# DLRM tower with a compressed interaction network: weight loads moved to ScalarE's queue, stores re-placed, last three fields gathered by whole tiles

## The chip, the cores and the metric

One core of a Trainium2 chip runs the whole kernel. The metric is device time in microseconds (us) of one execution. Beside the plain runs there is one profiled execution, with its trace; rows of it are quoted below. Engines are called PE (TensorE, matmul; PEld its weight loads), DVE (VectorE), ACT (ScalarE), POOL (GpSimd) and SP (SyncE, which here only issues DMAs). A "q" behind an engine's name (SPq, ACTq) is its sequencer issuing a DMA. `L403` is line 403 of the kernel before.

## The reference, cut to what matters

For each of 1024 batch rows 39 embedding rows of 16 numbers are looked up. Two interaction layers follow, then a small MLP on both layers' sums and a dense input of 16 numbers.

```python
e = jnp.stack([tbl_0[ids[:, 0]], ..., tbl_38[ids[:, 38]]], axis=1)      # [1024, 39, 16]
for W in (W0, W1):                                                      # W0 [128, 39*39], W1 [128, 128*39]
    inter = (x[:, :, None, :] * e[:, None, :, :]).reshape(B, last * F, D)
    x = jnp.einsum('bid,hi->bhd', inter, W)                             # x is e at first
    outs.append(x.sum(axis=-1))
h = jnp.concatenate([outs[0], outs[1], dense_ctx], axis=1)              # [1024, 272]
h = jnp.maximum(h @ W_top1 + b_top1, 0.0)
h = jnp.maximum(h @ W_top2 + b_top2, 0.0)
y = h @ W_top3
```

## The kernel before

**Tiles and chunks.** The batch is cut into 8 tiles of 128 rows, each tile into 4 chunks of 32, so the loops run over `c` = 0 to 31. A chunk has 512 columns (32 batch rows by 16 numbers).

**The way of a chunk.** (1) POOL gathers its embedding rows from the tables in HBM with indirect DMAs of 128 rows each (L403): ten gathers (`GATHERS`) hold the 39 fields and one row of ones, four fields (`PACK`) by 32 batch rows in each. The first gather holds the last three fields, 36 to 38, and the row of ones. In chunks 1 to 16 the 16 fields with the smallest tables (8 in chunks 9 to 12) are not gathered but computed by PE from one-hot codes, so these chunks have six (or eight) gathers. Eight chunks' gathers can be outstanding (`EMB_SLOTS`). (2) SP stores what was gathered to a DRAM buffer `scratch` (`store`, two DMAs, L310: all rows, and a second copy of 20 of them). For the computed fields ACT does so for four chunks at once (`store_small`, four DMAs, L442). (3) SP loads from `scratch` what the products need, with fields on partitions: `load` (six DMAs, L286, after waiting for the stores, `wait_for_rows`), `load_back` (four DMAs, L286) and `load_turned` (four DMAs, L301). (4) DVE multiplies pairs of fields (`multiply`, seven products in three steps n = 0, 1, 2, L565; n = 0 needs `load`, the others `load_back`) and prepares the operand of the second layer (`turn`, `diagonal`). (5) PE multiplies the pairs with W0 (`sum_pairs`, six groups g = 0 to 5 of four matmuls, each of two passes, L730) and the squares (L738); ACT copies the result (`copy_x1`, L449). (6) PE multiplies it with the embeddings (`gram_chunk`, L751), ACT copies that (`copy_gram`, L459). After each tile PE multiplies with W1 (`second_layer`, 39 matmuls, L766) and runs the MLP.

**Order.** Every engine's order is written out by hand, with semaphores between. DVE works one chunk ahead of PE: during chunk c it makes the one-hot codes of chunk c (`one_hots`, L612, where `AMID` names a group of four computed fields) and the products of chunk c + 1. PE multiplies the one-hot codes with the tables (`small_group`, L716) inside chunk c, after group g = 4 in chunk 0 and after g = 2 in later chunks (`LOOKED_UP_AT`); DVE sums them (`sum_group`). ACT's `store_small(1)` stands at the start of its chunk 4, after `copy_x1(3)` and ahead of `copy_gram(2)` and `copy_gram(3)`; `load(5)` waits for it.

**SP's queue** holds, for each chunk: `load(c)`, `load_back(c)`, `load_turned(c)` and, from chunk 1 to 23, `store(c + 1)` at a place that `STORED_AFTER` gives: 1 between `load` and `load_back`, 2 after `load_back`, 3 after `load_turned`. A missing entry is 1. SP also issues the loads of W1, eight pieces of 4 or 5 fields (`load_w1`, L342): three after chunk 0, one each after chunks 1, 2 and 3, two after chunk 4; and four DMAs of MLP weights after chunk 5 (`load_mlp`, L346). W1 is needed first in chunk 4, the MLP weights in chunk 6.

Of the kernel before, what the change touches and what calls it, by code (L numbers as in the profile page):

```python
# [6 lines left out]
I32 = mybir.dt.int32  # L7
# [44 lines left out]
S_ROWS = AGAIN_AT + AGAIN * PACK  # L52
STORES = 2


# [80 lines left out]

def build(nc, ids, ids_small, first_rows, table, small, depth, consts, w0a, w0b, w0_squares, w1, dense, wt1, wtd, wtd_strips, b1, wt2, b2, wt3, out):
    first_slot = [sum(depth[0:f]) for f in range(SMALL + 1)]
# [3 lines left out]
    with ExitStack() as ctx:  # L142
        def sb(name, shape, dt=F32):
            return ctx.enter_context(nc.sbuf_tensor(name, shape, dt))
# [4 lines left out]
        def sem(name):  # L149
            return ctx.enter_context(nc.semaphore(name))  # L150
# [59 lines left out]
        def x1_block(q):  # L210
# [58 lines left out]

        gathers = {c: GATHERS if span_of(c) is None else GATHERS - LOOKED_UP[span_of(c)] // PACK for c in range(ALL)}  # L270
        counted = {c: gathers[c] - (FIRST_PART if c == 0 else 0) for c in range(ALL)}
        gathers_before = {c: (gathered[c % EMB_SLOTS], 16 * sum(counted[x] for x in range(c % EMB_SLOTS, c + 1, EMB_SLOTS)))
                          for c in range(ALL)}
        stored_before = [(stored[c % 2], 16 * (STORES * (c // 2 + 1) + (c % 2 == 0))) for c in range(ALL)]

# [12 lines left out]
        def wait_for_rows(eng, c):  # L288
            h = span_of(c)
            eng.wait_ge(*stored_before[c])  # L290
            if h is not None:
                eng.wait_ge(small_stored, 16 * CHUNKS * (h + 1))
            if c >= SLOTS:
                eng.wait_ge(pairs_done, 3 * (c - SLOTS + 1))
# [12 lines left out]
        def _(sp):  # L307
# [31 lines left out]

            def load_w1(n):  # L340
                part = slice(n * FIELDS // W1_PIECES, (n + 1) * FIELDS // W1_PIECES)
                sp.dma_start(w1_sb[:, part, :], w1[:, part, :]).then_inc(w1_loaded, 16)  # L342

            def load_mlp():
                for dst, src in ((wt1_sb[:], wt1), (wt2_sb[:], wt2), (b2_sb[:], b2), (wt3_sb[:], wt3)):
                    sp.dma_start(dst, src).then_inc(mlp_loaded, 16)  # L346

            for dst, src in ((ids_sb[:], ids), (first_sb[:], first_rows)):
                sp.dma_start(dst, src).then_inc(ids_loaded, 16)
# [37 lines left out]
        @block.gpsimd  # L387
        def _(pool):
            def add_first(lo, hi):
                nc.gpsimd.tensor_tensor(rows_sb[:, lo:hi, :], ids_sb[:, lo:hi, :],  # L390
                                        first_sb[:, None, :].to_broadcast([P, hi - lo, GATHERS]),
                                        ALU.add).then_inc(rows_ready, 1)

            pool.wait_ge(ids_loaded, 32)
            add_first(0, 1)
            for c in range(ALL):
                e = c % EMB_SLOTS
                if c >= EMB_SLOTS:
                    pool.wait_ge(*stored_before[c - EMB_SLOTS])
                for g in range(gathers[c]):  # L400
                    if g == 0 and c <= 1:
                        pool.wait_ge(rows_ready, c + 1)
                    pool.indirect_dma_start(  # L403
                        out=emb[:, e, g, :], out_offset=None, in_=table,
                        in_offset=bass.IndirectOffsetOnAxis(ap=rows_sb[:, c, g:g + 1], axis=0),
                    ).then_inc(first_gathered if c == 0 and g < FIRST_PART else gathered[e], 16)
                    if c == 0 and g == 0:
                        add_first(1, ALL)

        @block.scalar  # L410
        def _(act):
# [277 lines left out]
        def _(pe):  # L689
# [290 lines left out]
```

## Time and profile before

| | us |
|---|---|
| median of 3 runs | 402.72 |
| lowest and highest | 401.92, 406.94 |
| the profiled execution's own time | 400.59 |
| its span, first to last instruction | 398.8 |
| PE busy in it | 370.3 (93%) |
| POOL busy | 270.9 (68%) |
| DVE busy | 221.9 (56%) |
| ACT busy | 90.4 (23%) |
| bytes moved by DMA | 51.83 MB |

The profiled execution takes 1.8 us more than its span, and the median lies 2.1 us above it. Busy shares are means over stages with different limits: the first 60 us, in which data come in, are not like the rest.

### The profile page before, as it was taken

The page shows a single profiled execution, that of the slowest core. Times are in us where ns is not written, and L with a number is a line of the kernel's source. Part 1 is how long each engine was busy: PE and PEld are TensorE (multiplying, and loading weights), DVE is VectorE, ACT ScalarE, POOL GpSimd, SP SyncE. Part 2 cuts the span into 40 slices and gives each one's busy share as a digit, 9 for nine tenths or more (in the row PEclk, how much of TensorE's full clock was granted, in tenths as well). Part 3 has the DMA queues.
Part 4 walks back from the last instruction along what each step waited for, and adds up shares of the span by engine and source line. Part 5 has one row for each costly group of instructions (what it writes and reads, how often), then busy time and mean ns, then how long its engine had stood idle before and what let it go on. Part 6 is the DMA issues. An engine that isn't in the chain of part 4 may idle for free.

```text
span 398.8 us, 10323 instructions
## 1 busy us (share of the span) xinstructions
PE 370.3 (93%) x4272; PEld 352.0 (88%) x4272; DVE 221.9 (56%) x409; ACT 90.4 (23%) x224; POOL 270.9 (68%) x270
## 2 busy tenths in 40 slices
PE   1749589999999999999999999999999999999987
PEld 1429479999899999999999999999999999999986
DVE  4967597817887967553556346552755153524300
ACT  6240003220232202230223022220422042203312
POOL 5777777777777777777777777777777777740000
PEclk9999669999999999999999999999999999999999
DMA  7367778859787771567776546545544554344000
GB/s 239 45 150 179 175 191 184 165 126 231 173 188 169 167 179 17 117 161 162 170 153 154 125 124 139 112 91 138 127 87 81 128 135 88 70 124 122 9 2 0
DMA packets 104077, 51.83 MB, mean 130 GB/s; under 512 B 73696, under 2 KB 86496, under 8 KB 104000
## 3 DMA queue, kind: packets, MB, share of 16 engines
q1 hardware_dynamic: 87772, 48.02, 47.8%
q0 software_dynamic: 8448, 2.18, 6.9%
q10 hardware_dynamic: 7812, 1.00, 1.6%
q8 instruction: 33, 0.54, 0.6%
q14 instruction: 12, 0.10, 0.1%
HBM read 47.20 MB, written 3.95 MB: 128 GB/s over the span
## 4 chain that ended last, share of the span: by engine, by line
PE 66%; SPq 11%; DMA 9%; DVE 5%; POOL 5%; issue 4%; ACTq 1%; ACT 0%; DVEq 0%
PE x_ps L730 32%; PE misc_ps L766 15%; PE gram_ps L751 6%; SPq L286 6%; POOL emb L403 4%; PE x_ps L738 4%; PE misc_ps L782 3%; DMA scratch<-emb 2%; DVE hot L612 2%; DMA turn_in<-scratch 2%; SPq L310 2%; SPq L301 2%; DVE pairs L565 2%; DMA emb<-table_dram,rows_sb 2%; DMA scratch<-small_emb 2%
## 5 line engine op out<-in xcount | busy, mean ns | idle before, releaser
L403 POOL DMA_INDIRECT emb<-table_dram,rows_sb x264 | 269.7, 1022 | 80.4 <-issue 79.8
L565 DVE TENSOR_TENSOR pairs<-items 127x512 f32<-127x512 f32 x224 | 141.9, 686 | 130.6 <-PE x_ps L738 66.0
L730 PE MATMUL x_ps<-w,pairs 127*128 127x128 f32 x1536 | 194.9, 284 | 8.8 <-DVE pairs L565 8.8
L730 PEld LDWEIGHTS x_ps<-w,pairs 127*128 127x128 f32 x1536 | 183.5, 197 | 12.0 <-DVE pairs L565 5.2
L766 PE MATMUL misc_ps<-gram,w_sb 128*128 128x128 f32 x624 | 71.2, 275 | 1.1 <-DVE gram L635 1.1
L766 PEld LDWEIGHTS misc_ps<-gram,w_sb 128*128 128x128 f32 x624 | 70.3, 192 | 1.3 <-issue 1.2
L459 ACT COPY gram<-gram_ps 128x320 f32<-128x320 f32 x126 | 45.5, 454 | 43.1 <-PE misc_ps L775 23.8
L449 ACT COPY x_sb<-x_ps 128x512 f32<-128x512 f32 x32 | 18.7, 585 | 148.5 <-PE x_ps L738 128.2
L612 DVE TENSOR_TENSOR hot<-ids_f,row_numbers 125x1280 bf16<-125x1280 f16 (+1 forms) x56 | 39.1, 757 | 0.0
L751 PE MATMUL gram_ps<-spread_e,x_sb 32*128 32x80 f32 x1024 | 36.3, 278 | 0.7 <-ACT x_sb L449 0.7
L751 PEld LDWEIGHTS gram_ps<-spread_e,x_sb 32*128 32x128 f32 x1024 | 31.5, 186 | 4.6 <-ACT x_sb L449 0.9
L716 PEld LDWEIGHTS hot_bank<-small_parts,hot 125*128 125x128 bf16 x432 | 14.8, 100 | 11.5 <-DVE hot L612 4.0
L716 PE MATMUL hot_bank<-small_parts,hot 125*128 125x48 bf16 x432 | 17.0, 190 | 7.7 <-DVE hot L612 7.1
L738 PE MATMUL x_ps<-ws,pairs 64*128 64x128 f32 (+1 forms) x256 | 22.9, 298 | 0.0
L464 ACT COPY z_sb<-misc_ps 128x128 f32<-128x128 f32 x8 | 2.1, 266 | 85.8 <-PE misc_ps L766 85.8
L738 PEld LDWEIGHTS x_ps<-ws,pairs 64*128 64x128 f32 (+1 forms) x256 | 16.8, 186 | 3.9 <-issue 0.2
L583 DVE TENSOR_TENSOR spread_e<-turned,consts_sb 128x256 f32<-128x256 f32 x64 | 18.3, 325 | 0.0
L575 DVE STREAM_TRANSPOSE turned<-turn_in 128x256 f32<-128x256 f32 x32 | 14.0, 437 | 3.7 <-DMA turn_in<-scratch 3.7
L782 PE MATMUL misc_ps<-hid,wt_sb 128*128 128x128 f32 x112 | 13.7, 275 | 0.0
L782 PEld LDWEIGHTS misc_ps<-hid,wt_sb 128*128 128x128 f32 x112 | 13.1, 192 | 0.0
L775 PE MATMUL misc_ps<-z_sb,wt_sb 128*128 128x128 f32 x56 | 10.8, 275 | 0.0
L774 PE MATMUL misc_ps<-gram,wt_sb 128*128 128x128 f32 x56 | 10.8, 275 | 0.0
(42 smaller groups left out, 98.8 us busy)
## 6 DMA issues: line engine op xcount, KB each, us to landing
items<-scratch SPq DMA_DIRECT2D x158, 144.0 KB
items<-scratch SPq DMA_DIRECT2D x125, 72.0 KB
emb<-table_dram,rows_sb POOLq DMA_INDIRECT x264
turn_in<-scratch SPq DMA_DIRECT2D x128, 32.0 KB
w_sb<-w_dram SPq DMA_DIRECT2D x7, 320.0 KB
scratch<-emb SPq DMA_DIRECT2D x32, 40.0 KB
scratch<-emb SPq DMA_DIRECT2D x15, 80.0 KB
ids_f<-ids_scratch SPq DMA_DIRECT2D x2, 512.0 KB, 6.2
```

The source lines that it names most:

```text
L286: eng.dma_start(dst, bass.AP(scratch.tensor, at + row * COLS, steps)).then_inc(done[slot], 16)
L403: pool.indirect_dma_start(out=emb[:, e, g, :], out_offset=None, in_=table, in_offset=bass.IndirectOffsetOnAxis(ap=rows_sb[:, c, g:g + 1], ...
L449: nc.scalar.copy(x1_sb[:, c % 2].rearrange("p (u q) i -> p u (q i)", u=2), x1_ps[:].rearrange("p (u n) -> p u n", u=2)[:, :, 0:2 * H]).the ...
L459: nc.scalar.copy(dst[:, :, r], gram_ps[r][:, 0:gram_cols].rearrange("p (q j b) -> p q j b", j=J, b=SB)).then_inc(done, 1)
L565: last = nc.vector.tensor_tensor(by_block(pairs[0:QUADS, buf, at + x, :]), by_strip(items[0:QUADS, slot, FACTOR[n], :]), by_strip(items[0: ...
L612: nc.vector.tensor_tensor(hot[0:SP, at % HOTS, 0:depth[f], :], ids_f16[0:SP, id_slot(n), x:x + 1, :].to_broadcast([SP, depth[f], P]), row_ ...
L716: mm = nc.tensor.matmul(hot_ps(n)[:, at:at + PARTS * WIDTH], hot[0:SP, (n * GROUP + x) % HOTS, m, :], small_parts[0:SP, first_slot[f] + m, ...
L730: mm = nc.tensor.matmul(x1_block(q), pairs[0:QUADS, c % 2, 1 + g, q * P:(q + 1) * P], w0[0:QUADS, g, :], start=(g == 0 and q % 2 == 0), st ...
L738: mm = nc.tensor.matmul(x1_block(q), pairs[rows, c % 2, 0, q * P:(q + 1) * P], ws[rows, :], start=False, stop=(c + 1 < ALL), skip_group_ch ...
L751: mm = nc.tensor.matmul(gram_ps[r][:, q * J * SB:(q + 1) * J * SB], x1_sb[rows, c % 2, q, :], spread_e[rows, c % SPREADS, q].rearrange("p ...
L766: mm = nc.tensor.matmul(misc_ps[:, 0:P], w1_sb[:, n, :], gram[:, j, :], start=(n == 0), stop=(n == FIELDS - 1))
L782: mm = nc.tensor.matmul(misc_ps[:, m * P:(m + 1) * P], wt2_sb[:, n, m * P:(m + 1) * P], hid1[:, n, :], start=(n == 0), stop=(n == M1 - 1))
```

## The change

1. **W1 and MLP weights are issued by ACT** in place of SP: pieces 0 to 3 of W1 after `store_small(0)`, ahead of chunk 0's copy, pieces 4 and 5 after `copy_x1(0)`, 6 and 7 after `copy_x1(1)`; the four MLP loads after `copy_x1(3)`, which puts them ahead of `store_small(1)`.
2. **Stores on SP**: `STORED_AFTER` is 2 for chunks 1, 3, 4 and 5 and 1 for all others. So `store(3)` moves ahead of `load_back(2)`, `store(5)` ahead of `load_turned(4)`, `store(6)` behind `load_back(5)`.
3. **One-hot matmuls** of chunks 1 to 3 stand after g = 4, where they stood after g = 2.
4. **The last three fields** are gathered from chunk 8 on for a whole tile: three gathers of 128 batch rows each (one for each field) ahead of the tile's first chunk, and the first gather of each chunk falls away. That is 18 gathers more and 24 fewer. SP stores them by one small DMA more in each of chunks 8 to 31. The row of ones of these chunks is written by one DMA after chunk 4. POOL adds the tables' first rows to the new indices by one operation at chunk 4.

```diff
-STORED_AFTER = {1: 2, 2: 2, 3: 2, 4: 3}
+STORED_AFTER = {1: 2, 3: 2, 4: 2, 5: 2}
...
-W1_AFTER = {0: range(0, 3), 1: range(3, 4), 2: range(4, 5), 3: range(5, 6), 4: range(6, 8)}
-MLP_AFTER = 5
+W1_FIRST = 4
+W1_AFTER = {0: range(4, 6), 1: range(6, 8)}
+MLP_AFTER = 3
...
             def store(c):
...
+                else:
+                    k, x = divmod(c - WHOLE_FROM, CHUNKS)
+                    sp.wait_ge(whole_gathered[k], 16 * LAST)
+                    sp.dma_start(scratch[c, 0:LAST * COLS].rearrange("(f b d) -> b f d", b=CB, d=WIDTH),
+                                 whole_emb[x * CB:(x + 1) * CB, k]).then_inc(stored[c % 2], 16)
+                    sp.wait_ge(*gathers_before[c])
+                    store_part(c, 1, gathers[c], CIRCLE_AT)
                     store_part(c, 1, 1 + AGAIN, AGAIN_AT)
...
-                for n in W1_AFTER.get(c, ()):
-                    load_w1(n)
-                if c == MLP_AFTER:
-                    load_mlp()
+                if c == EARLY:
+                    sp.dma_start(scratch[WHOLE_FROM:ALL, FILL * COLS:(FILL + 1) * COLS],
+                                 bass.AP(ones.tensor, 0, [[0, ALL - WHOLE_FROM], [1, COLS]])).then_inc(ones_stored, 16)
...
+                if c >= WHOLE_FROM and c % CHUNKS == 0:
+                    k = (c - WHOLE_FROM) // CHUNKS
+                    for f in range(LAST):
+                        pool.indirect_dma_start(
+                            out=whole_emb[:, k, f, :], out_offset=None, in_=table,
+                            in_offset=bass.IndirectOffsetOnAxis(ap=whole_ids[:, k, f:f + 1], axis=0),
+                        ).then_inc(whole_gathered[k], 16)
+                for g in range(1 if c >= WHOLE_FROM else 0, gathers[c]):
...
             store_small(0)
+            for n in range(W1_FIRST):
+                load_w1(n)
             for c in range(ALL):
...
                 copy_x1(c)
+                for n in W1_AFTER.get(c, ()):
+                    load_w1(n)
+                if c == MLP_AFTER:
+                    load_mlp()
...
-                    if g in LOOKED_UP_AT[c == 0][0:len(AMID.get(c, ()))]:
-                        small_group(AMID[c][LOOKED_UP_AT[c == 0].index(g)])
+                    if g in LOOKED_UP_AT[c <= EARLY][0:len(AMID.get(c, ()))]:
+                        small_group(AMID[c][LOOKED_UP_AT[c <= EARLY].index(g)])
```

(`WHOLE_FROM` is 8, `EARLY` 4, `LAST` 3; `load_w1` and `load_mlp` are the same functions with ACT as the issuing engine.)

The SP queue between chunk 0's last loads (`turn_in`, `ids_f`) and chunk 1's first, before:

```order
L301 DMA turn_in<-scratch 32x2x128 x4
L336 DMA ids_f<-ids_scratch 128x2048
L342 DMA w_sb<-w_dram 128x512
L342 DMA w_sb<-w_dram 128x640 x2
L310 DMA scratch<-emb 128x6x16
L310 DMA scratch<-emb 128x5x16
L286 DMA items<-scratch 36x1024
```

and now:

```order
L314 DMA turn_in<-scratch 32x2x128 x4
L357 DMA ids_f<-ids_scratch 128x2048
L323 DMA scratch<-emb 128x6x16
L323 DMA scratch<-emb 128x5x16
L297 DMA items<-scratch 36x1024
```

The three pieces of W1 (`w_sb`) no longer stand ahead of chunk 1's store (`scratch<-emb`) in this queue.

The ACT queue from `copy_x1(1)` to the copies of chunks 2 and 3 (`gram<-gram_ps`), before (`scratch<-small_emb` is `store_small(1)`):

```order
L459 COPY gram<-gram_ps 128x4x40x2 x4
L449 COPY x_sb<-x_ps 128x512
L459 COPY gram<-gram_ps 128x4x40x2 x4
L449 COPY x_sb<-x_ps 128x512
L442 DMA scratch<-small_emb 32x16x16 x4
L459 COPY gram<-gram_ps 128x4x40x2 x8
```

and now:

```order
L472 DMA w_sb<-w_dram 128x640 x2
L492 COPY gram<-gram_ps 128x4x40x2 x4
L482 COPY x_sb<-x_ps 128x512
L492 COPY gram<-gram_ps 128x4x40x2 x4
L482 COPY x_sb<-x_ps 128x512
L476 DMA wt_sb<-wt_dram 128x1024 x2
L476 DMA b_sb<-b_dram 128x2
L476 DMA wt_sb<-wt_dram 128x2
L467 DMA scratch<-small_emb 32x16x16 x4
L492 COPY gram<-gram_ps 128x4x40x2 x8
```

The four MLP loads (`wt_sb`, `b_sb`) now stand between chunk 3's copy and both the store and the eight copies that PE waits for in chunk 4.

PE in chunk 1, before (`x_ps<-w,pairs` are the pair groups, `hot_bank` the one-hot matmuls):

```order
L730 MATMUL x_ps<-w,pairs 128x128 x12
L716 MATMUL hot_bank<-small_parts,hot 128x48 x40
L730 MATMUL x_ps<-w,pairs 128x128 x12
L738 MATMUL x_ps<-ws,pairs 128x128 x4
L751 MATMUL gram_ps<-spread_e,x_sb 128x80 x16
```

and now:

```order
L769 MATMUL x_ps<-w,pairs 128x128 x20
L755 MATMUL hot_bank<-small_parts,hot 128x48 x40
L769 MATMUL x_ps<-w,pairs 128x128 x4
L777 MATMUL x_ps<-ws,pairs 128x128 x4
L790 MATMUL gram_ps<-spread_e,x_sb 128x80 x16
```

Two groups of pairs moved ahead of the one-hot matmuls, and so ahead of the wait for DVE's one-hot codes.

## Rows read from the trace of the kernel before

**Rows 1.** The page, busy time, share and instructions of each engine.
```profile
PE 370.3 (93%) x4272; PEld 352.0 (88%) x4272; DVE 221.9 (56%) x409; ACT 90.4 (23%) x224; POOL 270.9 (68%) x270
```

**Rows 2.** Busy time by stretch, with granted clock, DMA share, GB/s.
```profile
core 0: us, PE busy (x) PEld busy (x) DVE busy (x) ACT busy (x) POOL busy (x), PEclk, DMA share, GB/s
...
42.00:44.00 2.00, 0.00 (x0) 0.00 (x0) 1.29 (x2) 0.00 (x0) 1.70 (x2) 0.50 0.91 208
54.00:56.00 2.00, 2.00 (x11) 2.00 (x11) 1.61 (x3) 0.00 (x0) 1.56 (x2) 0.50 0.53 130
...
150.00:200.00 50.00, 50.00 (x564) 48.59 (x564) 27.76 (x54) 11.52 (x30) 38.26 (x39) 1.00 0.57 127
```

**Rows 3.** Timeline of PE, 0 to 100 us: start, length, what, [idle before, releaser].
```profile
44.03 2.08 PE L730 MATMUL x_ps<-w,pairs 127*128 127x128 f32 x8 [4.12 <-DVE pairs L565]
51.01 0.41 PE L716 MATMUL hot_bank<-small_parts,hot 125*128 125x48 bf16 x10 [1.47 <-DVE hot L612]
...
53.58 5.42 PE L730 MATMUL x_ps<-w,pairs 127*128 127x128 f32 x24
...
72.94 0.37 PE L716 MATMUL hot_bank<-small_parts,hot 125*128 125x48 bf16 x8 [0.27 <-DVE hot L612]
...
81.48 1.13 PE L751 MATMUL gram_ps<-spread_e,x_sb 32*128 32x80 f32 x32
...
93.98 2.84 PE L730 MATMUL x_ps<-w,pairs 127*128 127x128 f32 x24
```

**Rows 4.** Timeline of SP's queue, 26 to 92 us.
```profile
26.65 1.38 SPq L342 DMA_DIRECT2D w_sb<-w_dram  x3
32.23 0.96 SPq L310 DMA_DIRECT2D scratch<-emb  x2
37.16 4.35 SPq L286 DMA_DIRECT2D items<-scratch  x10
...
46.14 4.33 SPq L286 DMA_DIRECT2D items<-scratch  x10
...
54.37 1.41 SPq L342 DMA_DIRECT2D w_sb<-w_dram  x1
55.90 4.67 SPq L286 DMA_DIRECT2D items<-scratch  x10
...
89.33 0.90 SPq L346 DMA_DIRECT2D wt_sb<-wt_dram  x2
```

**Rows 5.** Waits of SP's queue, 13 to 62 us: total, times, longest.
```profile
SPq L292 <- DMA scratch<-small_emb: 3.2, 1, 3.2
```

**Rows 6.** DMA queues, 28 to 33 us: packets, MB, share (q1 SP, q10 ACT).
```profile
q1 hardware_dynamic: 672, 1.26, 91.0%
q10 hardware_dynamic: 893, 0.09, 15.8%
```

**Rows 7.** Timeline of DVE, 10 to 400 us.
```profile
42.69 1.29 DVE L565 TENSOR_TENSOR pairs<-items 127x512 f32<-127x512 f32 x2 [4.90 <-DMA items<-scratch]
...
92.58 1.85 DVE L565 TENSOR_TENSOR pairs<-items 127x512 f32<-127x512 f32 x3
...
367.44 1.29 DVE L565 TENSOR_TENSOR pairs<-items 127x512 f32<-127x512 f32 x2 [4.03 <-DMA items<-scratch]
```

**Rows 8.** Timeline of ACT, 0 to 110 us.
```profile
26.37 4.92 ACTq L442 DMA_DIRECT2D scratch<-small_emb  x4
...
76.80 1.93 ACTq L442 DMA_DIRECT2D scratch<-small_emb  x4
78.77 1.43 ACT L459 COPY gram<-gram_ps 128x320 f32<-128x320 f32 x4 [1.39 <-PE gram_ps L751]
```

**Rows 9.** Waits of PE, 62 to 140 us: total, times, longest.
```profile
PE hot_bank L716 <- DVE hot L612: 1.0, 4, 0.3
```

**Rows 10.** The costliest groups, POOL: count, busy and mean ns, idle before.
```profile
L403 POOL DMA_INDIRECT emb<-table_dram,rows_sb x264 | 269.7, 1022 | 80.4 <-issue 79.8 <-DMA scratch<-emb 0.3 <-POOL rows_sb L390 0.3
```

**Rows 11.** Timeline of POOL, 0 to 110 us: the addition to the indices.
```profile
5.38 0.81 POOL L390 TENSOR_TENSOR rows_sb<-ids_sb,first_sb 128x310 int32<-128x310 int32 x1
```

**Rows 12.** The chain that ended last, 300 to 399 us: start, length, what.
```profile
368.86 1.09 PE x_ps L730 x8
```

More of the change, by code:

```diff
@@ L30 @@
 GATHERS = -(-FIELDS // PACK)
+WHOLE = 2
+WHOLE_TILES = TILES - WHOLE
+WHOLE_FROM = WHOLE * CHUNKS
+ID_COLS = ALL * GATHERS
 MEMBERS = 4
@@ L53 @@
 STORES = 2
+STORES_OF = [STORES + (c == 0 or c >= WHOLE_FROM) for c in range(ALL)]
 A, B, C, T = (0, 1, 4, 14), (0, 2, 9, 17), (0, 5, 16), 6
@@ L134, with build @@
 C_ALL = C_NUMBERS + sum(DEPTHS)
-def build(nc, ids, ids_small, first_rows, table, small, depth, consts, w0a, w0b, w0_squares, w1, dense, wt1, wtd, wtd_strips, b1, wt2, b2, wt3, out):
+def build(nc, ids, ids_small, first_rows, ones, table, small, depth, consts, w0a, w0b, w0_squares, w1, dense, wt1, wtd, wtd_strips, b1, wt2, b2, wt3, out):
     first_slot = [sum(depth[0:f]) for f in range(SMALL + 1)]
@@ L236, in build @@
         first_gathered = sem("first_gathered")
+        whole_gathered = [sem(f"whole_gathered{x}") for x in range(WHOLE_TILES)]
+        ones_stored = sem("ones_stored")
         stored = [sem("stored0"), sem("stored1")]
@@ L270, in build @@
         gathers = {c: GATHERS if span_of(c) is None else GATHERS - LOOKED_UP[span_of(c)] // PACK for c in range(ALL)}
-        counted = {c: gathers[c] - (FIRST_PART if c == 0 else 0) for c in range(ALL)}
+        counted = {c: gathers[c] - (FIRST_PART if c == 0 else 1 if c >= WHOLE_FROM else 0) for c in range(ALL)}
         gathers_before = {c: (gathered[c % EMB_SLOTS], 16 * sum(counted[x] for x in range(c % EMB_SLOTS, c + 1, EMB_SLOTS)))
                           for c in range(ALL)}
-        stored_before = [(stored[c % 2], 16 * (STORES * (c // 2 + 1) + (c % 2 == 0))) for c in range(ALL)]
+        stored_before = [(stored[c % 2], 16 * sum(STORES_OF[c % 2:c + 1:2])) for c in range(ALL)]
         block = ctx.enter_context(nc.Block())
@@ L292, in wait_for_rows @@
                 eng.wait_ge(small_stored, 16 * CHUNKS * (h + 1))
+            if c == WHOLE_FROM:
+                eng.wait_ge(ones_stored, 16)
             if c >= SLOTS:
@@ L338, in load_ids @@
                                      [[0, P], [1, LOOKED_UP[h] * P]])).then_inc(ids_back[h], 16)
[L340 to L348, printed above, removed]
+            for dst, src in ((ids_all[:], ids), (first_sb[:], first_rows)):
                 sp.dma_start(dst, src).then_inc(ids_loaded, 16)
@@ L399, in _ @@
                     pool.wait_ge(*stored_before[c - EMB_SLOTS])
-                for g in range(gathers[c]):
+                if c == EARLY:
+                    nc.gpsimd.tensor_tensor(whole_ids, whole_ids,
+                                            first_sb[:, None, GATHERS:].to_broadcast([P, WHOLE_TILES, LAST]),
+                                            ALU.add).then_inc(rows_ready, 1)
+                if c == WHOLE_FROM:
+                    pool.wait_ge(rows_ready, 3)
+                if c >= WHOLE_FROM and c % CHUNKS == 0:
[6 more added lines that the diff above has]
+                for g in range(1 if c >= WHOLE_FROM else 0, gathers[c]):
                     if g == 0 and c <= 1:
@@ L443, in store_small, with load_w1, load_mlp @@
                                   small_emb[x * CB:(x + 1) * CB, h, skipped:SMALL, :]).then_inc(small_stored, 16)
+            def load_w1(n):
+                part = slice(n * FIELDS // W1_PIECES, (n + 1) * FIELDS // W1_PIECES)
+                act.dma_start(w1_sb[:, part, :], w1[:, part, :]).then_inc(w1_loaded, 16)
+            def load_mlp():
+                for dst, src in ((wt1_sb[:], wt1), (wt2_sb[:], wt2), (b2_sb[:], b2), (wt3_sb[:], wt3)):
+                    act.dma_start(dst, src).then_inc(mlp_loaded, 16)
             def copy_x1(c):
@@ L949 @@
     arrays = {
-        "ids": ids[:, gathered].reshape(ALL, CB, GATHERS, PACK).transpose(3, 1, 0, 2).reshape(P, ALL, GATHERS),
+        "ids": np.concatenate([ids[:, gathered].reshape(ALL, CB, GATHERS, PACK).transpose(3, 1, 0, 2).reshape(P, ID_COLS),
+                               ids[WHOLE * P:, CIRCLE:FIELDS].reshape(WHOLE_TILES, P, LAST).transpose(1, 0, 2).reshape(P, -1)],
+                              axis=1),
         "ids_small": ids_small,
-        "first_rows": np.repeat(first[gathered].reshape(GATHERS, PACK).T, CB, axis=0),
+        "first_rows": np.concatenate([np.repeat(first[gathered].reshape(GATHERS, PACK).T, CB, axis=0),
+                                      np.repeat(first[None, CIRCLE:FIELDS], P, axis=0)], axis=1),
+        "ones": np.ones((1, COLS), np.float32),
         "table": np.concatenate([x[f"tbl_{f}"] for f in order] + [ones]),
@@ L974 @@
     out = nc.dram_tensor("y_dram", (P, TILES), F32, kind="ExternalOutput").ap()
-    build(nc, *[aps[n] for n in ("ids", "ids_small", "first_rows", "table", "small")], depth,
+    build(nc, *[aps[n] for n in ("ids", "ids_small", "first_rows", "ones", "table", "small")], depth,
           *[aps[n] for n in ("consts", "w0a", "w0b", "w0_squares", "w1", "dense",
```

17 lines of the change are left out of this document (10 added, 7 removed).

## The prediction

> **What bounds the kernel now.** I read the page first: PE is busy for 370.3 of 398.8 us [rows 1], so about 28 us is all that PE can win without doing less. The table by stretches shows where they are. From 150 to 200 us PE is busy for 50.00 of 50 us at a granted clock of 1.00; from 42 to 44 us it does nothing, and from 54 to 56 us it is busy at 0.50, the lower level of 1.2 GHz [rows 2]. So the middle is bound by PE, and the loss is at the front. PE's timeline names it: chunk 1 starts at 44.03 after 4.12 us of idleness that DVE's products end, then 1.47 us pass for DVE's one-hot codes, then 24 matmuls take 5.42 us, which take 2.84 us at 93.98 [rows 3]. DVE itself had waited 4.90 us for chunk 1's data [rows 7]. SP's queue shows why: it issues three pieces of W1 at 26.65, can issue chunk 1's store only at 32.23, when its gathers have landed, and starts chunk 1's load at 37.16 [rows 4]; the last thing it waited for there was `store_small(0)`, for 3.2 us [rows 5]. Meanwhile the DMA engines are full: from 28 to 33 us SP's queue alone moves 1.26 MB with 91% of their time [rows 6].
>
> The end counts too. DVE's first product of chunk 31 is done at 367.44 + 1.29 = 368.73 after a wait for data [rows 7], and PE takes up that chunk at 368.86 [rows 12]: 0.13 us of slack. POOL needs (269.7 + 79.8) / 264 = 1.32 us for each gather and waits for others for 0.6 us in all [rows 10], so its gathers run at their own pace from start to end. **Whatever is won at the front is lost again at chunk 31 unless gathers come sooner.**
>
> **The change part by part**, against the profiled execution (span 398.8, own time 400.59, which is 2.13 below the median of 402.72).
>
> *A. W1 out of SP's queue, chunk 1.* The three pieces are 128 x (512 + 640 + 640) numbers of 4 bytes, 0.92 MB. At 1.26 MB in 5 us [rows 6] they fill the engines for 3.6 us ahead of chunk 1's gathers, stores and load. Upper bound: all of it, 3.6 us, still less than PE's 4.12. Lower bound: nothing, as ACT issues four pieces (1.25 MB) once `store_small(0)` is issued, by 26.37 + 4.92 = 31.29 [rows 8], and these meet chunk 1's store on the same engines. They can no longer stand ahead of that store in its own queue, nor ahead of `store_small(0)` in ACT's. I take 2.5, nearer to the upper end, because the wait that came last was `store_small(0)` [rows 5], which is now ahead of all W1.
>
> The Trainium skill (DMA: Bandwidth & Descriptors, "Issuing engines are not separate DMA queues") states that DMAs of different issuing engines run on the same 16 engines and interleave, so that a second issuer saves only issue time. In rows 6 the two queues' shares add up to over 100%, which agrees with sharing. By that rule A would be 0, as SP's 1.38 us of issue lie beside the wait for gathers; that is a rival below.
>
> *B. One-hot matmuls after g = 4, chunk 1.* PE's wait of 1.47 us [rows 3] falls beside two more groups of pairs: +1.5. The half clock is counted at nothing: the idle gap shrinks from 4.12 to about 1.6 us, but PE still waits for DVE within chunk 1, so it may fall again. If it stays up, the 24 matmuls alone give 5.42 - 2.84 = 2.6 more. Bounds 0 and 4.1. PE at the end of chunk 1: A + B = 4.0 earlier.
>
> *C. Loads of chunks 2 and 3.* This lasts only if data keep up. SP starts loads at 37.16, 46.14 and 55.90 [rows 4], steps of 9.0 and 9.8 us. The first step stays: `store(2)` keeps its place. In the second `store(3)` moves ahead of four of ten issues of 4.33 us, 1.7 us, and the piece of W1 of 1.41 us leaves, which the store's landing then covers: I take 1.8 (bounds 0 and 3.1). Against it, pieces 4 and 5 come near 40 us, earlier than before, 0.66 MB or 2.6 us of engine time; I charge 0.5, as the engines were not full there (share 0.91 and 0.53 in two stretches, [rows 2]). DVE's chain at chunk 3: 2.5 - 0.5 + 1.8 = 3.8. PE waited 0.27 us for it at 72.94 [rows 3]; the wait now comes after two more groups, so PE's 4.0 can pass. **At the end of chunk 3: 4.0.**
>
> *D. Four MLP loads on ACT after `copy_x1(3)`.* Four issues of `store_small(1)` took 1.93 us [rows 8], so four more cost 1.9. Behind them wait `store_small(1)` and `copy_gram(2)`, which ended at 78.77 + 1.43 = 80.20 [rows 8]; PE's `gram_chunk(3)`, which waits for it, began at 81.48 [rows 3]. Slack 1.28, so PE waits 0.6. Bounds: 0, and 3.6 if four issues take 4.92 us as at 26.37. `load(5)` waits for `store_small(1)`, whose packets now follow 1.05 MB in ACT's queue: 4.2 us at the rate of rows 6. Slack there: chunk 5's last products were done at 92.58 + 1.85 = 94.43 [rows 7] and needed after three groups, 93.98 + 2.84 = 96.82 [rows 3], so 2.4; `store(6)` behind `load_back(5)` gives two issues, about 1.0 (0.96 for the two at 32.23), and PE's own wait 0.6. That is 4.0 against 4.2: no charge, but no cover left. **-0.6.**
>
> *E. MLP loads out of SP's queue.* Four issues of 0.45 us [rows 4] no longer stand ahead of `load(6)`. PE's four short waits for one-hot codes from 62 to 140 us are 1.0 in all [rows 9]; I take 0.4 (bounds 0 and 1.0).
>
> *F. Gathers.* 24 fewer and 18 more: six fewer, 6 x 1.32 = 7.9 us. The added operation is at most the 0.81 us of the like one on 310 columns [rows 11]. So chunk 31's rows come 7.1 us sooner, and with the 0.13 of slack PE may be 7.2 us earlier there. By itself this gives nothing; it is the lid on A to E. SP's extra store per chunk, about 0.5 us by those of rows 4, stands ahead of the wait for gathers in late chunks and is covered by it. A tile's first chunk pays three gathers and saves one, so its rows come 2.6 us later than the shift of the tile before it; in chunk 8 POOL has that time: it has 58 gathers ahead of it, which end near 58 x 1.32 = 77 us, when PE has not started chunk 5 (93.98).
>
> Sum: 4.0 - 0.6 + 0.4 = 3.8, under the lid. Span 395.0, execution 396.8, and by the same difference a median of **398.9**.
>
> **The rivals.**
> 1. *The lid.* A comes in full and the clock stays up in chunk 1, so the front gives 7 or more, and the last chunk's gathers end it: 402.7 - 7.2 = 395.5. For it: the 2.6 us of slow matmuls. Against: DVE paces chunks 1 to 3.
> 2. *Same bytes, same engines.* A is 0. PE wins 1.5 in chunk 1, DVE's chain 1.8 - 0.5 = 1.3, so 1.3 - 0.6 + 0.4 = 1.1: 401.6. For it: 91% in rows 6, and one piece more than before near 31 us. Against: the queue order.
> 3. *The end does not move.* If chunk 31 waits for landing DMAs and not for POOL, part 4 relieves nothing and all gain ends there: 402.6. Against: POOL's steady 1.32 us.
> 4. *Slower: ACT's queue in chunk 4.* MLP issues stall as at 26.37 (4.92 us): PE loses 3.6 at `gram_chunk(3)`, and `store_small(1)` lands 4.9 + 4.2 = 9.1 later, 9.1 - 4.0 - 3.0 (the loss just taken, less the 0.6 in the slack) = 2.1 more in chunk 5, whose 24 matmuls then run at half clock, 2.6. With rival 2's front of 1.3 and E's 0.4 that is 6.6 slower: 409.3. It decides as soon as ACT's stall exceeds the front's gain by its 4.0 us of slack in chunk 5. Against: the engines are quieter there.
>
> **How the numbers follow.** Forecast 0.54 (its own range 396.5 to 400.9), the lid 0.16, same bytes 0.17, the end 0.05, slower 0.08. The range 394.8 to 404.0 takes in rivals 2 and 3, most of the lid, and the lower part of rival 4; it leaves out about 0.15. Two per cent is about what a measurement of this kernel can tell from no change: that is below 394.7 or above 410.8. Only the far side of the lid is below, 0.10; the far side of rival 4 is above, 0.03; the rest, 0.87, is within.
>
> **What would show it.** Right: chunk 1's load starts near 34.7, PE's gap ahead of chunk 1 is under 2 us, the one-hot wait in chunk 1 is gone, loads 2 and 3 are 8 us apart, a wait of about 0.6 us stands before `gram_chunk(3)`, POOL ends about 7 us sooner, and chunk 31 is ready 2 to 4 us ahead of PE. Wrong: a first load still near 37 (rival 2), PE waiting for chunk 31 (the lid or rival 3), an idle PE in chunk 5 (rival 4), or new waits around chunk 8, where the whole-tile gathers come in.

## The result, and the profile after

| | before | after |
|---|---|---|
| median of 10 runs each, taken side by side | 403.27 | 407.73 |
| lowest and highest | 400.33, 408.46 | 405.26, 410.94 |
| ratio, 95% interval | 1 | 1.0129 [1.0083, 1.0176] |
| profiled execution, own time | 400.59 | 406.07 |
| its span | 398.8 | 404.2 |
| start of `second_layer(0)` on PE | 85.17 | 90.05 |
| from there to the end of the span | 313.6 | 314.1 |

The changed kernel is slower by 1.3%, some 5 us. That is within 2%, but outside the predicted range and on the other side of no change. The ratios here and below leave out slow executions, over 1.5% above the fastest of their kernel, while the medians hold all, so a ratio is not the quotient of two medians. The last two lines of the table tell where to look: the profiled execution lost 4.9 of its 5.4 us before PE began the first tile's second layer.

PE's timeline of the changed kernel, 28 to 92 us (start, length, what, idle time before and what ended it):

```profile
31.52 7.20 PE L769 MATMUL x_ps<-w,pairs 127*128 127x128 f32 x40 [5.63 <-DVE pairs L604]
...
46.15 2.07 PE L769 MATMUL x_ps<-w,pairs 127*128 127x128 f32 x8 [4.79 <-DVE pairs L604]
50.53 5.39 PE L769 MATMUL x_ps<-w,pairs 127*128 127x128 f32 x32 [2.31 <-DVE pairs L604]
...
59.03 1.13 PE L790 MATMUL gram_ps<-spread_e,x_sb 32*128 32x80 f32 x32
...
71.77 2.05 PE L769 MATMUL x_ps<-w,pairs 127*128 127x128 f32 x16 [1.40 <-DVE pairs L604]
74.97 2.05 PE L769 MATMUL x_ps<-w,pairs 127*128 127x128 f32 x16 [1.15 <-DVE pairs L604]
...
84.50 1.16 PE L769 MATMUL x_ps<-w,pairs 127*128 127x128 f32 x8 [0.66 <-DVE pairs L604]
86.36 1.13 PE L790 MATMUL gram_ps<-spread_e,x_sb 32*128 32x80 f32 x32 [0.70 <-ACT gram L492]
```

Chunk 1 begins at 46.15 after 4.79 us of idleness, where it had begun at 44.03 after 4.12 [rows 3]; a wait of 2.31 us follows inside it, and chunk 3 waits twice, 1.40 and 1.15. All of these end with DVE's products. PE's waits on DVE's products add up to:

```profile
PE x_ps L769 <- DVE pairs L604: 15.9, 6, 5.6
```

In the kernel before the same line of the view read 8.8 us in 3 waits. DVE was late because its loads were. SP's queue after:

```profile
32.94 0.96 SPq L323 DMA_DIRECT2D scratch<-emb  x2
38.67 4.34 SPq L297 DMA_DIRECT2D items<-scratch  x10
43.05 1.33 SPq L323 DMA_DIRECT2D scratch<-emb  x2
...
50.02 2.79 SPq L297 DMA_DIRECT2D items<-scratch  x6
...
59.04 5.15 SPq L297 DMA_DIRECT2D items<-scratch  x10
64.25 1.13 SPq L323 DMA_DIRECT2D scratch<-emb  x2
...
71.25 4.33 SPq L297 DMA_DIRECT2D items<-scratch  x10
```

The loads of chunks 1 to 3 come at 38.67, 50.02 and 59.04, against 37.16, 46.14 and 55.90 [rows 4], and chunk 4's at 71.25 against 65.62. The row to read is the one above each load: `store(2)` is issued at 43.05, and the load that waits for it starts 7.0 us later; before, 41.56 to 46.14, 4.6 us. `store(4)` takes 64.25 to 71.25, 7.0 us; before, 5.0. The chain that ended last names the same two waits, behind that for `store(1)`:

```profile
33.36 5.29 DMA scratch<-emb
...
43.48 6.51 DMA scratch<-emb
...
64.69 6.55 DMA scratch<-emb
```

And ACT's queue shows what was issued at those moments:

```profile
28.64 4.13 ACTq L472 DMA_DIRECT2D w_sb<-w_dram  x4
41.43 0.86 ACTq L472 DMA_DIRECT2D w_sb<-w_dram  x2
59.18 0.82 ACTq L472 DMA_DIRECT2D w_sb<-w_dram  x2
...
79.97 1.02 ACTq L476 DMA_DIRECT2D wt_sb<-wt_dram  x2
81.02 0.46 ACTq L476 DMA_DIRECT2D b_sb<-b_dram  x1
81.51 0.45 ACTq L476 DMA_DIRECT2D wt_sb<-wt_dram  x1
82.61 2.14 ACTq L467 DMA_DIRECT2D scratch<-small_emb  x4
84.80 1.42 ACT L492 COPY gram<-gram_ps 128x320 f32<-128x320 f32 x4 [4.25 <-issue]
```

Two pieces of W1, 0.66 MB, enter ACT's queue at 41.43, 1.6 us ahead of `store(2)`, and two more at 59.18, 5.1 us ahead of `store(4)`. When the first pair came, SP's queue was still issuing chunk 1's loads (38.67 to 43.01), which stand ahead of `store(2)`. The DMA queues of the changed kernel from 43 to 46 us, packets, MB and share of the 16 engines' time (q1 is SP's, q10 ACT's):

```profile
q1 hardware_dynamic: 133, 0.22, 27.6%
q10 hardware_dynamic: 204, 0.47, 55.0%
```

then from 46 to 49 us:

```profile
q1 hardware_dynamic: 1843, 0.43, 73.7%
q10 hardware_dynamic: 74, 0.16, 14.2%
```

and in the kernel before from 43 to 46 us:

```profile
q1 hardware_dynamic: 1710, 0.41, 75.1%
```

A store of chunk 2 is 128 x 11 rows of 16 numbers, by estimate some 1400 packets of 64 bytes. From 43 to 46 us SP's queue got through only 133 packets, and they hold 1.7 KB each (0.22 MB / 133): these are still the loads of chunk 1, while W1 had 55.0% of the engines' time. The small packets followed from 46 us, when most of W1 was through, and then as fast as three microseconds earlier in the kernel before (1843 packets against 1710). So here the store came late because the loads ahead of it in its queue were late. DVE's second pair of products says the same, as it needs `load_back(1)`, the last of these loads; first before, then changed:

```profile
45.12 1.35 DVE L565 TENSOR_TENSOR pairs<-items 127x512 f32<-127x512 f32 x2 [1.14 <-DMA items<-scratch]
```

```profile
49.18 1.29 DVE L604 TENSOR_TENSOR pairs<-items 127x512 f32<-127x512 f32 x2 [3.09 <-DMA items<-scratch]
```

The last of these loads was issued by 41.51 and 43.01; DVE could use it 3.6 and 6.2 us later. From that wait comes the one of 2.31 us of PE inside chunk 1.

The end of the kernel did what part 4 was to do. POOL's last gather, and DVE's products of chunk 31 with PE's first matmuls on them:

```profile
348.23 0.95 POOL L428 DMA_INDIRECT emb<-table_dram,ids_all  x1 [0.31 <-issue]
```

```profile
368.81 2.49 DVE L604 TENSOR_TENSOR pairs<-items 127x512 f32<-127x512 f32 x4
```

```profile
374.27 1.16 PE L769 MATMUL x_ps<-w,pairs 127*128 127x128 f32 x8
```

POOL's gathers end at 349.2, where they had ended at 354.3, and DVE has made all four of these products 3.0 us before PE takes them up (368.81 + 2.49 = 371.30).

### The profile page after: what moved, and what is told of

It reads as the page before. It is cut to its first block, busy times and chain, and to the rows that moved or that the text cites. A ratio compares the mean times of both kernels' runs of the same rounds, so it can differ in the third digit from the quotient of the medians.

```text
span 404.2 us, 10345 instructions
## 1 busy us (share of the span) xinstructions
PE 369.0 (91%) x4272; PEld 350.5 (87%) x4272; DVE 221.4 (55%) x409; ACT 90.5 (22%) x224; POOL 267.6 (66%) x265
## 4 chain that ended last, share of the span: by engine, by line
PE 64%; SPq 15%; DMA 10%; POOL 5%; issue 3%; DVE 2%; ACTq 0%; ACT 0%; DVEq 0%
PE x_ps L769 31%; PE misc_ps L805 15%; SPq L297 10%; PE gram_ps L790 6%; DMA scratch<-emb 5%; POOL emb L428 4%; PE x_ps L777 4%; PE misc_ps L821 3%; SPq L314 3%; SPq L323 2%; DMA emb<-table_dram,ids_all 1%; PE misc_ps L814 1%; PE misc_ps L813 1%; DMA items<-scratch 1%; DMA turn_in<-scratch 1%
## 5 line engine op out<-in xcount | busy, mean ns | idle before, releaser
L428 POOL DMA_INDIRECT emb<-table_dram,ids_all x240 | 247.2, 1030 | 72.9 <-issue 72.0
L421 POOL DMA_INDIRECT whole_emb<-table_dram,ids_all x18 | 18.9, 1051 | 5.5 <-issue 5.5
L667 DVE TENSOR_TENSOR hid_sum<-misc_ps,dense_part 128x512 f32<-128x512 f32 x7 | 4.8, 679 | 15.0 <-PE misc_ps L814 15.0
```

Of the source, the lines that this page charges most:

```text
L421: pool.indirect_dma_start(out=whole_emb[:, k, f, :], out_offset=None, in_=table, in_offset=bass.IndirectOffsetOnAxis(ap=whole_ids[:, k, f: ...
L428: pool.indirect_dma_start(out=emb[:, e, g, :], out_offset=None, in_=table, in_offset=bass.IndirectOffsetOnAxis(ap=ids_sb[:, c, g:g + 1], a ...
```

## The experiments

The theories, by the letters that the expectations use. **Q**: W1 in ACT's queue shares the engines with the stores and loads of chunks 1, 2 and 4, ahead of which it no longer stands in order. **T**: its bytes come too early and too much at once, whatever the queue. **M**: the MLP loads on ACT cost. **G**: the whole-tile gathers cost or gain. **S**: the new store places cost. **P** and **F4** split Q: the two pairs beside `store(2)` and `store(4)`, or the first four pieces. **E**: the gain of the whole-tile gathers comes from POOL's earlier end. The ratios are to the kernel before, run beside each set. Its median was 404.60, 404.32, 401.48 and 403.76 in the four sets, so ratios of one set are compared first.

**First set: the parts one at a time.** `e1`: the changed kernel with W1 and MLP loads back on SP.

```diff
-W1_FIRST = 4
-W1_AFTER = {0: range(4, 6), 1: range(6, 8)}
-MLP_AFTER = 3
+W1_AFTER = {0: range(0, 3), 1: range(3, 4), 2: range(4, 5), 3: range(5, 6), 4: range(6, 8)}
+MLP_AFTER = 5
-                act.dma_start(w1_sb[:, part, :], w1[:, part, :]).then_inc(w1_loaded, 16)
+                sp.dma_start(w1_sb[:, part, :], w1[:, part, :]).then_inc(w1_loaded, 16)
```

> The changed kernel with W1 and the MLP weights issued by SP again, in the places of before; stores, one-hot matmuls and whole-tile gathers as changed. Theory Q (on ACT's queue the pieces of W1 share the DMA engines with the stores of chunks 1, 2 and 4, which took 5.3, 6.5 and 6.6 us to land in the changed kernel; in SP's queue they stand behind these stores): no slower than before, 0 to 4 us faster; store(2) lands within 5 us. Theory G (the loss comes from the whole-tile gathers: larger id loads, first gathers 1.3 us later, one more DMA on SP per chunk): still 3 to 5 us slower than before. Theory S (the loss comes from where the stores stand): also 3 to 5 us slower; run e4 then tells S from G.

`e2`: the kernel before with part 1 alone (the same lines the other way).

> The kernel before with W1 and the MLP weights issued by ACT as in the change, all else as before. Theory Q: 4 to 7 us slower than before, with the landing of store(2) over 6 us and loads of chunks 2 to 4 late by 3 to 6 us. Theories G and S: within 1.5 us of before.

`e3`: the kernel before with part 4 alone.

> The kernel before with the whole-tile gathers alone. Theory Q: within 1.5 us of before, as nothing waits for gathers until the end, where chunk 31 is tied with PE; POOL ends about 5 us sooner and chunk 31 is ready several us ahead of PE. Theory G: 3 to 5 us slower, with chunk 0 later by 1.3 us.

`e4`: the kernel before with parts 2 and 3 alone.

```diff
-STORED_AFTER = {1: 2, 2: 2, 3: 2, 4: 3}
+STORED_AFTER = {1: 2, 3: 2, 4: 2, 5: 2}
-                    if g in LOOKED_UP_AT[c == 0][0:len(AMID.get(c, ()))]:
+                    if g in LOOKED_UP_AT[c <= EARLY][0:len(AMID.get(c, ()))]:
```

> The kernel before with the new places of the stores and of the one-hot matmuls of chunks 1 to 3. Theory Q: 0 to 3 us faster than before (PE's wait for one-hot codes in chunk 1 goes, store(3) lands sooner), unless the last chunk's gathers hold the end, then 0 to 0.5. Theory S: 3 to 5 us slower.

| | ratio, 95% | median |
|---|---|---|
| e1 all but part 1 | 0.9962 [0.9923, 1.0002] | 402.76 |
| e2 part 1 alone | 1.0086 [1.0047, 1.0125] | 406.82 |
| e3 part 4 alone | 0.9932 [0.9891, 0.9974] | 401.32 |
| e4 parts 2 and 3 | 1.0001 [0.9964, 1.0038] | 403.01 |

Part 1 is the loss, though in e2 it is about 3.5 us, less than the 4 to 7 that Q expected. Parts 2 and 3 are worth nothing measurable, and part 4 alone, which was priced at nothing by itself, wins 0.7%.

**Second set: which weights, and is it the queue alone.** `e5`: the changed kernel with only the MLP loads back on SP, after chunk 5. `e6`: with only W1 back on SP.

> The changed kernel with the four MLP loads alone back on SP after chunk 5; W1 stays on ACT. Theory Q (W1 beside the stores of chunks 1 to 4 is the cost): still 2.5 to 5 us slower than before, at most 1.5 us faster than the changed kernel. Rival M (the MLP loads ahead of store_small(1) and copy_gram(2) on ACT are the cost): as run e1, 0 to 3 us faster than before.

> The changed kernel with W1 alone back on SP in its places of before; the MLP loads stay on ACT after copy_x1(3). Theory Q: within 1.5 us of run e1, so 0 to 3 us faster than before. Rival M: 3 to 6 us slower than before.

`e7`: the kernel before with W1 on ACT's queue but spread in time.

```diff
-W1_AFTER = {0: range(0, 3), 1: range(3, 4), 2: range(4, 5), 3: range(5, 6), 4: range(6, 8)}
+W1_FIRST = 3
+W1_AFTER = {0: range(3, 4), 1: range(4, 5), 2: range(5, 6), 3: range(6, 8)}
```

> The kernel before with W1 on ACT, in the numbers of before: three pieces ahead of chunk 0's copy, one each after copy_x1(0), (1) and (2), two after copy_x1(3); all else as before. Tells the queue from the time of issue. If sharing the engines from a second queue is what costs, at any time (theory Q as stated): 2 to 5 us slower than before. If it is the bunching (eight pieces by the end of chunk 1 instead of five, theory T): within 1.5 us of before.

`e8`: part 4 alone, with no W1 behind chunk 0 on SP.

```diff
-W1_AFTER = {0: range(0, 3), 1: range(3, 4), 2: range(4, 5), 3: range(5, 6), 4: range(6, 8)}
+W1_AFTER = {1: range(0, 2), 2: range(2, 4), 3: range(4, 6), 4: range(6, 8)}
```

> Run e3 (whole-tile gathers alone) with W1 still on SP but no piece behind chunk 0: two pieces each after chunks 1 to 4. If the three pieces ahead of chunk 1's store cost what step A of the prediction says, 1 to 3.6 us faster than run e3, with load(1) starting at 33.5 to 36 us. If load(1) is held by the other transfers of the first 35 us (ids_f, chunk 0's loads, store_small(0)): within 1 us of e3, load(1) still near 37.

| | ratio, 95% | median |
|---|---|---|
| e5 W1 on ACT, MLP on SP | 1.0066 [1.0022, 1.0109] | 406.39 |
| e6 MLP on ACT, W1 on SP | 1.0003 [0.9966, 1.0040] | 404.20 |
| e7 W1 on ACT, spread | 1.0016 [0.9977, 1.0055] | 404.25 |
| e8 part 4, W1 later on SP | 0.9930 [0.9889, 0.9972] | 401.47 |

From e1 to e5 is W1's move: 1.0%, 4 us. From e1 to e6 is the MLP's: 0.4%. Both compare two sets. By e7 a second queue that carries its pieces one at a time after the first three costs nothing that can be measured. That is what T expected; Q as it was stated, a cost at any time, missed. e8 speaks on step A, what chunk 1 gains if no W1 stands ahead of it:

```profile
31.92 0.97 SPq L322 DMA_DIRECT2D scratch<-emb  x2
35.17 4.35 SPq L296 DMA_DIRECT2D items<-scratch  x10
```

From store to load it takes 3.25 us; with three pieces of W1 ahead it was 4.9 [rows 4]. So the three pieces cost 1.7 us, not 2.5, and the gain is gone by chunk 4 (7.2 us from `store(4)` to its load, with all W1 on SP); the time is that of e3.

**Third set: which pieces, and where part 4 wins.** `e9` is e5 with the two pairs later, `e10` is e5 without the first four, `e11` is e3 with `WHOLE = 4` (whole-tile gathers from tile 4), `b1` is the kernel before against itself.

```diff
-W1_AFTER = {0: range(4, 6), 1: range(6, 8)}
+W1_AFTER = {2: range(4, 6), 3: range(6, 8)}
```

> Run e5 (the changed kernel with the MLP loads back on SP) with pieces 4 to 7 of W1 two chunks later: after copy_x1(2) and copy_x1(3) in place of (0) and (1); the first four stay ahead of chunk 0's copy. Theory P (the pairs beside store(2) and store(4) are what costs): 2 to 5 us faster than e5, so about as run e1 (0 to 3 us faster than before), store(2) landing within 5.2 us. Rival F4 (the first four pieces cost, beside chunk 1's store): as e5, 1.5 to 4 us slower than before.

```diff
-W1_FIRST = 4
-W1_AFTER = {0: range(4, 6), 1: range(6, 8)}
+W1_FIRST = 0
+W1_AFTER = {0: range(0, 2), 1: range(2, 4), 2: range(4, 6), 3: range(6, 8)}
```

> Run e5 with no piece of W1 ahead of chunk 0's copy: two each after copy_x1(0), (1), (2) and (3), all on ACT. Theory P: still 1.5 to 4 us slower than before, although chunk 1's load starts 1 to 2.5 us sooner (near 35 to 36.5). Rival F4: as run e1 or better, 0 to 4 us faster than before.

> Run e3 (whole-tile gathers alone) with them from tile 4 on in place of tile 2, so that nothing differs from before up to chunk 15 and the last chunks' rows come 2 to 4 gathers (2.6 to 5.3 us) sooner. Theory E (e3's gain is won at the end: in many executions of the kernel before PE waits for chunks 29 to 31, and its clock falls in that wait): 1 to 3 us faster than before. Rival (e3 gains by fewer gathers beside the front's and the middle's DMAs): within 0.8 us of before.

> The kernel before itself, for a second profiled execution and the spread between two groups of the same kernel. Theory E: ratio within 0.4% of 1, and in this execution, or in one at the median or above, PE waits 1 us or more for products of chunks 29 to 31, against 0.1 in the execution first profiled.

| | ratio, 95% | median |
|---|---|---|
| e9 pairs late | 1.0000 [0.9963, 1.0037] | 402.41 |
| e10 no first four | 1.0023 [0.9991, 1.0056] | 402.23 |
| e11 whole tiles from tile 4 | 1.0019 [0.9989, 1.0050] | 401.60 |
| b1 before | 1.0018 [0.9979, 1.0056] | 403.47 |

With the pairs moved away from them, `store(2)` and `store(4)` are back at 4.35 and 4.8 us (e9). Without the first four pieces (e10) load(1) starts at 35.04, 2.9 us after its store, and both stores still take 6.25 and 7.9 us beside their pairs, yet P's expected loss of 1.5 to 4 us did not come. In e10 the pair came (40.28) after the last of chunk 1's loads was issued (39.39), so W1 met the small packets of `store(2)` themselves; the queues from 42 to 44 us:

```profile
q10 hardware_dynamic: 218, 0.45, 72.5%
q1 hardware_dynamic: 637, 0.09, 30.0%
```

That is 319 of SP's packets in a microsecond, against 570 in the kernel before (1710 in 3 us). So W1 on the second queue delays whatever SP's queue holds at that moment, loads or store.

e11 seemed to refute theory E, but the kernel before had its shortest median in this set, and e3 was not in it. b1 spoke for E as expected: its profiled execution, of 407.33 us, waits 3.22 and 0.72 us for products of chunk 29.

**Fourth set: the two open points side by side.** `g1` is e1 with W1 in SP's queue after the chunks after which the change issues it; `g2` is e5 again, so that between g1 and g2 only W1's queue differs, and with it the pieces' place behind SP's stores; `g3` is e3 and `g4` is e11 again.

```diff
-W1_AFTER = {0: range(0, 3), 1: range(3, 4), 2: range(4, 5), 3: range(5, 6), 4: range(6, 8)}
+W1_AFTER = {0: range(0, 4), 1: range(4, 6), 3: range(6, 8)}
```

> The changed kernel with the MLP weights back on SP after chunk 5 and W1 on SP's queue too, but at the times at which the change issues it: four pieces after chunk 0's loads, two after chunk 1's (right behind store(2)), two after chunk 3's (right behind store(4)). Beside the run with W1 on ACT at these times (1.0066 of before) only the queue differs. Theory Q (in SP's queue the pieces stand behind store and loads, and only ACT's queue lets them meet store(2) and store(4)): store(2) issue to load(2) back to about 4.7 us, store(4) to load(4) to about 5, ratio 0.996 to 1.001. Rival T (the bytes come too early and bunched, whatever the queue): both stay near 7 us, or the loads behind the pieces become late by as much; ratio 1.004 to 1.009.

> The changed kernel with only the MLP weights back on SP, once more, so that the run with W1 bunched on SP has its partner on the same chip. Theories Q and T both expect what it gave before: 1.0066 within 0.004, store(2) to load(2) near 7 us. If it comes out under 1.002, the cost of the bunch on ACT depends on the group of runs and both theories lose their main number.

> The kernel before with only part 4 (whole-tile gathers from tile 2), once more, beside the next kernel with them from tile 4. If its gain is real: 0.993 within 0.004. If the gain came from a group of runs in which before happened to be long (404.6 there, 401.5 and 402.7 in others): 0.998 to 1.002.

> The kernel before with whole-tile gathers from tile 4 on. Theory E (the gain is POOL's earlier end, and 3 us of the 5 remain here): within 0.002 of the run from tile 2. Rival (the gain is won in tiles 2 and 3): at least 0.004 above the run from tile 2. If both lie at 0.998 to 1.002, there is no gain to place.

| | ratio, 95% | median | `store(2)` to load | `store(4)` to load |
|---|---|---|---|---|
| g1 bunch on SP | 0.9955 [0.9917, 0.9993] | 402.26 | 4.45 | 6.0 |
| g2 bunch on ACT | 1.0071 [1.0039, 1.0104] | 406.13 | 6.5 | 7.1 |
| g3 part 4 alone | 0.9946 [0.9918, 0.9975] | 401.25 | 4.2 | 5.5 |
| g4 part 4 from tile 4 | 0.9954 [0.9921, 0.9988] | 401.82 | 4.4 | 5.1 |

g1 and g2 have intervals that do not touch: the same pieces between the same chunks cost 1.2% more on ACT's queue than on SP's, where they cost nothing against e1 (0.9962). SP's queue in g1:

```profile
41.61 0.97 SPq L322 DMA_DIRECT2D scratch<-emb  x2
42.63 1.95 SPq L313 DMA_DIRECT2D turn_in<-scratch  x4
44.62 0.90 SPq L362 DMA_DIRECT2D w_sb<-w_dram  x2
46.06 2.81 SPq L296 DMA_DIRECT2D items<-scratch  x6
```

The pair stands behind the store (44.62, where ACT issued it at 41.35 in g2), and the load that waits for the store starts as early as before the change. Its queues from 43 to 46 us, and then those of g2:

```profile
q1 hardware_dynamic: 1880, 0.43, 77.0%
```

```profile
q1 hardware_dynamic: 347, 0.25, 29.6%
q10 hardware_dynamic: 237, 0.55, 60.1%
```

So T, a cost whatever the queue, falls: bunched on SP's queue, the bytes cost nothing. Q holds for the bunch, though by e7 not for pieces one at a time. Queue and place were changed together here: on SP's queue the pairs also come 3.3 and 4.2 us later, behind `store(2)` and `store(4)`. The Trainium skill (DMA: Bandwidth & Descriptors, "Queues, rings and completion order") says that each of the 16 engines goes round the queues that have work, a packet from each in turn, and takes the descriptors of one queue in their order. The trace agrees in that both queues move in the same stretch and the store's packets come behind the loads of their own queue; the shares, 29.6 and 60.1%, are not equal.

The other traces bear this out for `store(2)`: to its load it takes 4.2 to 4.9 us in the eleven with W1 on SP, and 6.2 to 7.3 in the six with a piece on ACT's queue just ahead (the changed kernel, e2, e5, e7, e10, g2). For `store(4)` the groups overlap: 4.8 to 7.2, and 6.7 to 7.9 in the five with a pair ahead. `second_layer(0)` starts at 84.0 to 87.5 us in the ten with all weights on SP, and at 88.5 to 90.9 in the four with the bunch on ACT.

g3 and g4 lie 0.1% apart, both below before. e11 and g4 are one kernel, with medians of 401.60 and 401.82; between the two sets it was the kernel before that moved (401.48 and 403.76). So the gain comes with the gathers of the last four tiles, as theory E expects. How a late chunk looks where part 4 is missing is seen in e4, on PE at chunk 29:

```profile
344.48 1.65 PE L730 MATMUL x_ps<-w,pairs 127*128 127x128 f32 x8 [1.94 <-DVE pairs L565]
346.85 5.29 PE L730 MATMUL x_ps<-w,pairs 127*128 127x128 f32 x24 [0.72 <-DVE pairs L565]
```

PE waits twice for data, and the 24 matmuls behind take 5.29 us at a granted clock of 0.50 (347 to 350 us), the lower of the two levels; at the upper one they took 2.84 [rows 3]. POOL's last gather started at 355.77 there, in g4 at 351.28 and in g3 at 347.04. Only single executions are profiled, so that such late waits make up the whole 0.5 to 0.7% was not shown.

## Why the prediction was wrong

**The steps that failed are A and, by more, the 0.5 charged in C for pieces 4 and 5.** A said that the pieces in ACT's queue "can no longer stand ahead of that store in its own queue" and took 2.5 us of gain of a possible 0 to 3.6. With no W1 near chunk 1's store the gain is 1.7 (e8) to 2.0 us (e10: 2.9 from store to load, against 4.9). In the changed kernel, with four pieces on ACT's queue, nothing of it came: from `store(1)` to chunk 1's load it took 5.7 us. The load is 1.5 us later, 0.7 of it by the store's own later issue (32.94 against 32.23), 0.8 by this. Starts that differ by about a microsecond occur in executions of one kernel too (the first store is issued at 14.49 and 15.76 in two of the kernel before). The bound "below nothing" was missing.

**C's sign was wrong for the same reason.** I charged 0.5 us for pieces 4 and 5 near 40 us, "as the engines were not full there"; at `store(2)` they cost 2.4 (7.0 us against 4.6). The steps between loads became 11.4 and 9.0 us, where the forecast had 9.0 and 8; they had been 9.0 and 9.8. The mean share of the engines was not the measure (from 41 to 46 us it is 0.83 before and 0.87 after). What counted was that SP's queue still held chunk 1's loads and behind them the store on the critical path, and that W1 on another queue took 55.0% of the engines' time beside them. In SP's queue the pieces had stood behind loads and store, the order of the queue acting as a priority that the move gave up.

C's 1.8 for the earlier `store(3)` was too large as well: without pairs on ACT's queue beside the stores the second step is 9.2 (e4) and 9.3 us (e9), 0.5 to 0.6 less than 9.8. So the forecast of 4.0 at the front would have failed even without the collision. In e9 PE is 4.9 us ahead of before at the end of chunk 1 (54.73 against 59.58), but waits for data in chunk 3 (1.37), and `second_layer(0)` starts at 83.81 against 85.17, 1.4 us ahead.

**B was right in kind, and larger than its 1.5**: the matmuls with the embeddings that follow chunk 1 start at 59.03 on PE, against 59.58 before, though the chunk had begun 2.1 us later. Of these 2.7 us won, 1.9 are the clock, which B had counted at nothing: the 48 pair matmuls of the chunk took 8.6 us where they had taken 10.5 (granted clock 0.81 from 50 to 60 us, 0.62 from 51 to 60 before). Its side effect was missed: with the last one-hot group after g = 4, `store_small(1)` is ready later. In g1, where the MLP loads are on SP, ACT still starts it 2.0 us after `copy_x1(3)` ends (75.60 to 77.58), and PE waits 0.57 before `gram_chunk(3)`.

**D** said 0.6 at that place and 0.70 was found, but that is luck, as it came for that other reason: the four issues at 79.97 to 81.96 end before `store_small(1)` starts at 82.61, and g2, without them, waits 0.88 there. In e6 the place does pay: its four store issues take 4.89 us behind the MLP's, and PE waits 3.8, as rival 4 had priced it (3.6); chunk 5 then did not wait. Over runs the move costs 0.4% (e1 to e6) and 0.6% (e5 to the changed kernel), 2 us; each of the two differences is about as large as its uncertainty.

**E** can't be told from noise. **F** was right in kind, 5.2 us sooner against 7.1 predicted. "By itself this gives nothing" was wrong: 0.5 to 0.7%. With 0.13 us of slack in the execution that I read, I should have expected executions in which the slack is negative. (F's 58 gathers ahead of chunk 8 are 52 by the counts of the kernel, 10 + 7 x 6; nothing hangs on it.)

**Rivals.** Rival 2 had the right rule, shared engines, but let it take the gain only to nothing. The Trainium skill (DMA: Bandwidth & Descriptors, "Issuing engines are not separate DMA queues") speaks against the move, and the trace agrees and goes further: not only no gain, but 4 us lost. Rival 4 came nearest in time, 409.3, by another mechanism; in chunk 5 the PE timeline has only two waits, of 0.23 and 0.27 us, for one-hot codes. The lid and rival 3 did not come into play: chunk 31 was ready 3.0 us early.

Open: why e7, with `store(2)` at 6.6 us, and e9 and e10, with half the bunch, cost so little. e10 shows both delays and starts chunk 1's load 2.1 us earlier; whether that alone makes up for them was not separated. A pair on ACT's queue issued just behind `store(2)` was not run.

## What to carry to other kernels

Bulk loads that share a queue with urgent transfers stand behind them at no cost that was measured, if they are issued behind them (g1). Moved to a second queue they run beside them: from `store(2)` to the load that waits for it took 7.0 us for 4.6. So before moving a load, look at what the urgent queue still holds at that moment, per queue and stretch, and not at the mean share of the engines. Then, a gain in one chunk is worth what the next chunks' loads leave of it: 4.9 us had shrunk to 1.4 by `second_layer(0)` in e9. And where the slack of one profiled execution is near zero, relieving that place can pay by itself: the whole-tile gathers alone, without the rest of the change, make a kernel that beats both (0.993 and 0.995 of before).

## What the runs showed of the hardware

Four DMA issues of one form on ACT's queue (`store_small`) took 1.93 us before; behind the MLP issues they took 2.14 with 0.65 us between (the changed kernel), and 4.89 with 0.05 us between (e6). From issue to landing a piece of W1 of 320 KB took 5.8 us (median of two) on ACT's queue beside SP's loads and store, and 3.8 us on SP's queue in g1, both from 39 to 50 us.

```profile
w_sb<-w_dram ACTq DMA_DIRECT2D x2, 320.0 KB, 5.8
```

```profile
w_sb<-w_dram SPq DMA_DIRECT2D x2, 320.0 KB, 3.8
```
